# A non-local attention layer: the query convolution in two column strips, every low part on GpSimd, y turned two tiles at once

## The chip, the cores and the metric

The kernel runs on one core of a Trainium2 chip. Its time is the device time of one launch, in microseconds; a kernel's time is the median of several launches.

## The reference, cut to what matters

Two layers run one after the other over eight frames of 128 channels and 96 x 96 positions. Layer 0 is a local attention over neighbouring positions; nothing of it changes here. Layer 1 is a non-local block:

```python
g_x     = maxpool2(conv1x1(x, g_w, g_b))          # values, 64 channels, 2304 keys
theta_x = conv1x1(x, theta_w, theta_b)            # queries, 64 channels, 9216 positions
phi_x   = maxpool2(conv1x1(x, phi_w, phi_b))      # keys, 64 channels, 2304 keys
attn = softmax(einsum('bqc,bck->bqk', theta_x, phi_x))
y    = einsum('bqk,bkc->bqc', attn, g_x)
out  = conv1x1(y, W_w, W_b) * inv + (beta - mean * inv) + x
```

All arrays are fp32. To stay near fp32 accuracy on fast matmuls, the kernel splits several operands into a high part, in a short type, and a low part, the rest.

## The kernel before, in words

Layer 1 (`layer1`, from line 862) takes a frame in 18 chunks of 512 query positions (`QC`), and a chunk over 18 tiles of 128 keys (`KT`). Each engine has its own program in a block, the same loops everywhere (`chunk_loop`, then `chunk(b, g, i, u, first, last)`, with `kt` as the tile), and the engines meet at semaphores. Nothing is planned by a tool: the order is that of the code.

In slot `kt` of a chunk, TensorE computes the scores of key tile `kt` for 512 queries (`scores`, lines 1159 and 1161: a low and a high product into `st_ps`), some maximum scores of the next chunk (`max_scores`, line 1133, 20 parts in slots 0 to 12, three buffers of `mx_ps`), and the values of tile `kt - 4` (`values`, line 1176: for each of four query tiles the high and the low part of the probabilities against `v_t`). Slot 4 has no values; slot 5 has those of tiles 0 and 1, after `divide` has read the sums of the previous chunk out of `o_ps`. ScalarE turns the scores into probabilities (line 1324), into a ring of six tiles. The low part of a tile of probabilities is the fp32 value less its bf16 half (`low_parts`, line 1023): of every three tiles GpSimd makes two and VectorE one (`by_pool`), each with its own semaphore (`low_pool`, `low_dve`), and `values` waits for the one that belongs to its tile.

Single jobs sit in fixed slots and share one PSUM bank, `m_ps`:

- slots 4 to 9, the previous chunk's result: `divide` on VectorE (lines 1441 to 1450, writes `y_sb`), `turn_y` on TensorE in slot 7 (line 1184, four transposes of 128 x 64 to partitions 0 to 63), `take_y` on ScalarE (line 1310, high part, scaled), `low_y` on VectorE in slot 8 (line 1456, low part to partitions 64 to 127), `conv_out` on TensorE in slot 9 (lines 1189 and 1190), `take_z` on ScalarE (line 1315), and GpSimd's `residual` after its low part of tile 10 (line 1091), which is then stored.
- slot 11, the query convolution of the chunk after the next: `conv_q` (line 1124, one fp32 matmul of 512 columns; the weights `w_q` hold theta twice, so q comes out on both halves of the partitions), `take_q` on ScalarE (line 1300: the rounded q on all 128 partitions; line 1301: a bf16 copy on 64), `low_q` on VectorE in slot 12 (line 1419: the low part over partitions 64 to 127).
- slots 13 to 16, the maximum: `finish_max`, `max_row`, `take_max`, `low_max`. Slots 14 and 16 of the middle 12 chunks of a frame also hold a key and value convolution of the next frame (`conv_kv`, line 1140).

VectorE's order in a slot is: `divide` in slot 4, the low part of tile `kt - 1` if it is VectorE's, the maxima of the slot (line 1424), then the single job.

Of the kernel before, what the change touches and what calls it, by code (L numbers as in the profile page):

```python
# [861 lines left out]
def layer1(nc, frames, x_dram, out_dram, g_w, g_b, theta_w, theta_b, phi_w, phi_b, W_w, W_b,  # L862
# [33 lines left out]
    RING_P = 6  # L896
    POOL_LOW = 2
    LIFT = 12 * math.log(2.0)
# [3 lines left out]
    with ExitStack() as ctx:  # L902
# [20 lines left out]
        v_scale = sb("v_scale", [CI, 1])  # L923
        v_unscale = sb("v_unscale", [CI, 1])
        v_unscale_next = sb("v_unscale_next", [CI, 1])
# [50 lines left out]
        exp_done = sem("exp_done")  # L976
        low_pool = sem("low_pool")
        low_dve = sem("low_dve")
        pv_done = sem("pv_done")
# [12 lines left out]
        PER = POS // XLOADS  # L992
        CREDIT = UNROLL

        def prob_high(kt):
# [19 lines left out]
        chunk_group = [None]  # L1015

        def by_pool(kt):
            return kt % 3 < POOL_LOW

        def low_parts(eng, kt, g, done):  # L1020

            eng.wait_ge(exp_done, g * KT + (kt + 1))
            eng.tensor_tensor(probs_low[:, kt % RING_P, :], probs[:, kt % RING_P, :], prob_high(kt),  # L1023
                              ALU.subtract).then_inc(done, 1)

# [57 lines left out]
        def _(pool):  # L1083
# [11 lines left out]
            def chunk(b, g, i, u, first, last):  # L1095
                before = (u + UNROLL - 1) % UNROLL
                for kt in range(KT):
                    if by_pool(kt):
                        low_parts(pool, kt, g, low_pool)
                    if kt == 10 and not first:  # L1100
                        residual(b, g - 1, chunk.before(i, u), before)
# [12 lines left out]
        def _(pe):  # L1114
# [7 lines left out]
            def conv_q(slot, j, u):  # L1122

                pe.matmul(m_ps[:, :], w_q[:, :],  # L1124
                          x_sb[:, bass.ds(slot, 1), bass.ds(j * QC, QC)].rearrange("p a n -> p (a n)"),
                          start=True, stop=True).then_inc(q_done, 1)

# [36 lines left out]
            def values(kt, g):  # L1164

                if by_pool(kt):
                    pe.wait_ge(low_pool, g * (KT * POOL_LOW // 3) + (kt // 3 * POOL_LOW + kt % 3 + 1))
                else:
                    pe.wait_ge(low_dve, g * (KT * (3 - POOL_LOW) // 3)
                               + (kt // 3 * (3 - POOL_LOW) + kt % 3 - POOL_LOW + 1))  # L1170
                for q in range(QT):
                    o = o_ps[:, q // 2, (q % 2) * VW:(q % 2 + 1) * VW]
                    pairs = [(o, prob_high(kt), v_t[:, kt, :]),
                             (o[:, 0:LO], probs_low[:, kt % RING_P, :], v_t[:, kt, 0:LO])]
                    for n, (out, part, v) in enumerate(pairs if q < QT - 1 else pairs[::-1]):
                        mm = pe.matmul(out, part[:, q * P:(q + 1) * P], v,  # L1176
                                       start=(kt == 0 and q % 2 == 0 and n == 0), stop=(kt == KT - 1 and n == 1),
                                       skip_group_check=True)
                mm.then_inc(pv_done, 1)

            def turn_y(g, more=()):
                wait_apart(pe, (zeroed, 7), [(y_ready, g + 1), *more])
                for q in range(QT):
                    mm = pe.transpose(m_ps[0:CI, q * P:(q + 1) * P], y_sb[:, q, :], ident[:, :])
                mm.then_inc(yt_done, 1)
# [100 lines left out]
        def _(act):  # L1286
# [11 lines left out]
            def take_q(u, g):  # L1298
                act.wait_ge(q_done, g + 1)
                act.activation(q_hl[:, u, :], m_ps[:, :], ACT.Identity, bias=B_Q)  # L1300
                act.activation(q_mx[0:CI, u, :], m_ps[0:CI, :], ACT.Identity, bias=B_Q[0:CI]).then_inc(q_copied, 1)

# [5 lines left out]
            def take_y(g):  # L1308
                act.wait_ge(yt_done, g + 1)
                act.activation(y_hl[0:CI, :], m_ps[0:CI, :], ACT.Copy, scale=v_unscale[:, :]).then_inc(yt_copied, 1)  # L1310

# [50 lines left out]
            def start():  # L1362
# [6 lines left out]
                take_v(1)  # L1369
                act.copy(v_unscale[:, :], v_unscale_next[:, :])  # L1370
                take_q(1, 1)
                take_max(0, 0)

            def end(b):
# [5 lines left out]
                act.wait_ge(yt_low, g + 1)  # L1380
                act.copy(v_unscale[:, :], v_unscale_next[:, :])
                take_z(UNROLL - 1, g)
# [5 lines left out]
        def _(dve):  # L1388
# [28 lines left out]
            def low_q(u, g):  # L1417
                dve.wait_ge(q_copied, g + 1)
                dve.scalar_tensor_tensor(q_hl[CI:P, u, :], m_ps[CI:P, :], B_Q[CI:P],
                                         q_hl[CI:P, u, :].bitcast(F32), ALU.add, ALU.subtract).then_inc(q_low, 1)  # L1420

# [32 lines left out]
            def low_y(g):  # L1454
                dve.wait_ge(yt_copied, g + 1)
                dve.scalar_tensor_tensor(y_hl[CI:P, :], m_ps[0:CI, :], v_unscale[:, :], y_hl[0:CI, :].bitcast(F32),  # L1456
                                         ALU.mult, ALU.subtract).then_inc(yt_low, 1)

# [33 lines left out]
            def chunk(b, g, i, u, first, last):  # L1492
# [3 lines left out]
                for kt in range(KT + 1):  # L1496
                    if kt == LAG - 0 and not first:
                        divide(g - 1)
                    if kt > 0 and not by_pool(kt - 1):
                        low_parts(dve, kt - 1, g, low_dve)  # L1500
                    if kt < KT:
# [122 lines left out]
```

## Time and profile before

| | |
|---|---|
| median of 3 runs | 5481.2 us (5477.99 to 5482.51) |
| the profiled execution | 5472.88 us |
| its span | 5471.1 us |
| TensorE, matmuls | 5152.1 us busy, 94% |
| VectorE | 4736.3 us busy, 87% |
| ScalarE | 3325.0 us busy, 61% |
| GpSimd | 2869.3 us busy, 52% |
| granted clock of TensorE, mean | 0.984 |

The span is from the first to the last instruction; the execution's own time has a little around it. Engines appear as PE (TensorE matmuls), PEld (TensorE weight loads), DVE (VectorE), ACT (ScalarE), POOL (GpSimd). A matmul's row has its start and a modelled end, and neighbours overlap, so the pace of TensorE is read from start to start. "x4" after a row says how many instructions it merges. An idle time in brackets names the instruction that ended it. Layer 1 runs from about 2000 us to the end.

### The profile page before, as it was taken

To read this page: it belongs to the slowest core of one execution; us is meant where nothing else is said; L and a number is where in the kernel's file an instruction comes from. 1 tells how busy PE (TensorE), PEld (TensorE's weight loads), DVE (VectorE), ACT (ScalarE), POOL (GpSimd) and SP (SyncE) were. 2 spreads that over 40 slices of the span, in tenths; PEclk is the share of its full clock that TensorE was granted. 3 is DMA by queue.
4 is the path that set the end of the run, shared out by engine and by line. 5 is a ranking of instruction groups with operands and counts; after the bars stand their busy time and mean duration, and the time that the engine had idled before them with its cause. 6 is when DMAs were issued, how large, how long until landed. Compare 5 with 4: busy or idle time off the path is not lost.

```text
span 5471.1 us, 173036 instructions
## 1 busy us (share of the span) xinstructions
PE 5152.1 (94%) x71486; PEld 3678.7 (67%) x71486; DVE 4736.3 (87%) x10063; ACT 3325.0 (61%) x6507; POOL 2869.3 (52%) x3130
## 2 busy tenths in 40 slices
PE   4999999999999969999999999999999999999999
PEld 3777777777777746666666666666666666666666
DVE  2888888888888869999998998999999999998998
ACT  0666666666766635565565566556556556556556
POOL 1444444444444425555565565556555555555555
PEclk9999999999999979999999999999999999999999
DMA  6666666666666520001001001001001001000000
GB/s 133 124 133 133 134 129 128 128 128 133 134 129 133 115 85 11 13 13 46 13 13 47 11 13 47 13 13 46 13 13 45 13 13 47 11 13 13 13 11 15
DMA packets 620330, 330.58 MB, mean 60 GB/s; under 512 B 583995, under 2 KB 585449, under 8 KB 615273
## 3 DMA queue, kind: packets, MB, share of 16 engines
q1 hardware_dynamic: 619561, 319.60, 26.1%
q8 instruction: 571, 9.36, 0.7%
q14 instruction: 198, 1.62, 0.1%
HBM read 211.25 MB, written 108.28 MB: 58 GB/s over the span
## 4 chain that ended last, share of the span: by engine, by line
PE 34%; DVE 28%; issue 1%; ACT 1%; DMA 0%; SPq 0%; POOL 0%; POOLq 0%; ACTq 0%
DVE part_max L1424 16%; PE o_ps L1176 9%; PE st_ps L1161 6%; PE st_ps L1159 6%; PE mx_ps L1133 5%; DVE probs_low L1023 4%; PE mx_ps L1140 3%; PE m_ps L1124 2%; DVE y_sb L1450 2%; DVE y_hl L1456 2%; PE m_ps L1189 1%; PE m_ps L1155 1%; DVE o_sb L1446 1%; DVE o_sb L1441 1%; PE m_ps L1190 1%
## 5 line engine op out<-in xcount | busy, mean ns | idle before, releaser
L1023 POOL TENSOR_TENSOR probs_low<-probs 128x512 f16<-128x512 f32 x1728 | 1830.6, 1066 | 1434.6 <-ACT probs L1324 1413.6
L1324 ACT ACTIVATE probs<-st_ps 128x512 f32<-128x512 f32 x2592 | 1522.8, 594 | 879.8 <-PE st_ps L1161 859.5
L1424 DVE TENSOR_REDUCE part_max<-mx_ps 128x1 f32<-128x512 f32 (+1 forms) x2900 | 1672.1, 626 | 50.0 <-PE mx_ps L1133 39.9
L1161 PE MATMUL st_ps<-q_hl,k_hi 128*128 128x512 f32 x2592 | 1514.7, 584 | 0.0
L1176 PE MATMUL o_ps<-v_t,probs 128*128 128x129 f16 x10368 | 1328.8, 223 | 2.6 <-DVE o_sb L1446 2.3
L1176 PEld LDWEIGHTS o_ps<-v_t,probs 128*128 128x128 bf16 x10368 | 930.2, 98 | 518.2 <-issue 354.7
L1176 PE MATMUL o_ps<-v_t,probs_low 128*128 128x65 f16 x10368 | 1027.8, 193 | 0.0
L1159 PE MATMUL st_ps<-q_mx,k_lo 128*128 128x512 bf16 x2592 | 991.5, 383 | 7.2 <-DVE q_mx L1434 7.2
L1133 PE MATMUL mx_ps<-k_hi,q_hl 128*128 128x512 f32 (+1 forms) x2720 | 887.1, 382 | 27.0 <-DVE part_max L1424 26.2
L1176 PEld LDWEIGHTS o_ps<-v_t,probs_low 128*128 128x128 f16 x10368 | 860.9, 99 | 43.1 <-issue 43.1
L1023 DVE TENSOR_TENSOR probs_low<-probs 128x512 f16<-128x512 f32 x864 | 813.2, 941 | 86.0 <-ACT probs L1324 81.5
L836 POOL TENSOR_TENSOR probs_low<-probs 128x336 f16<-128x336 f32 x576 | 430.6, 748 | 805.3 <-ACT probs L668 805.3
L668 ACT ACTIVATE probs<-neg_s,lifted 128x336 f32<-128x336 f32 x576 | 331.3, 575 | 551.7 <-DVE lifted L757 539.7
L1133 PEld LDWEIGHTS mx_ps<-k_hi,q_hl 128*128 128x128 f32 x2720 | 516.5, 190 | 215.8 <-DVE part_max L1424 115.3
L1161 PEld LDWEIGHTS st_ps<-q_hl,k_hi 128*128 128x128 f32 x2592 | 498.9, 192 | 50.9 <-issue 47.7
L460 PE MATMUL s_ps<-th,q_all 128*32 128x240 f32 (+1 forms) x9216 | 454.3, 315 | 1.8 <-ACT b_all L633 1.3
L460 PEld LDWEIGHTS s_ps<-th,q_all 128*32 128x32 f32 x9216 | 242.2, 110 | 312.1 <-issue 214.0
L476 PE MATMUL y_ps<-g_far,p_t 80*32 80x192 bf16 x6912 | 317.1, 248 | 60.7 <-ACT p_t L673 58.5
L1159 PEld LDWEIGHTS st_ps<-q_mx,k_lo 128*128 128x128 bf16 x2592 | 252.7, 97 | 139.6 <-issue 116.2
L673 ACT COPY p_t<-t_high_ps 96x512 bf16<-96x512 bf16 x576 | 329.4, 572 | 14.9 <-PE t_high_ps L549 9.8
L831 POOL TENSOR_TENSOR f_rgb<-f_relu,rgb_mask 110x128 f32<-110x128 f32 x576 | 333.1, 578 | 0.0
L754 DVE CUSTOM_DVE_ANT_0 neg_s<-s_ps,mask 128x336 f32<-128x336 f32 x576 | 290.9, 505 | 40.1 <-PE s_ps L460 29.5
(167 smaller groups left out, 8464.2 us busy)
## 6 DMA issues: line engine op xcount, KB each, us to landing
g_far<-layer_g SPq DMA_DIRECT2D x96, 720.0 KB, 6.1
g_near<-layer_g SPq DMA_DIRECT2D x96, 432.0 KB, 4.8
x_rows<-in_x_dram SPq DMA_DIRECT2D x96, 384.0 KB, 5.6
layer_out<-z_row SPq DMA_DIRECT2D x96, 384.0 KB, 6.5
x_sb<-layer_out SPq DMA_DIRECT2D x32, 1152.0 KB, 9.2
out_dram<-res SPq DMA_DIRECT2D x144, 256.0 KB, 2.0
layer_g<-g_parts SPq DMA_DIRECT2D x96, 288.0 KB, 3.2
gr_win<-rgb_fields_padded SPq DMA_DIRECT2D x480, 33.5 KB
```

What stands on the lines that cost most here:

```text
L460: mm = pe.matmul(s_ps[j * STRIP:(j + 1) * STRIP, ct % 2, at:end], q_all[:, r % R2, c0:c0 + STRIP_COLS, :].rearrange("p c f -> p (c f)"), t ...
L668: act.activation(probs[:, ct % RP, :], neg_s[:, ct % 2, :], ACT.Exp, bias=lifted[:, ct % 2:ct % 2 + 1], scale=-1.0, accum_out=sums[:, ct:c ...
L673: act.copy(p_t[:, n % 2, :, :], th_ps[0:KB, 0:BLOCKS * P].rearrange("p (k q) -> p k q", q=P)).then_inc(t_act, 1)
L831: pool.tensor_tensor(f_rgb[:, ct, :], f_relu[:, ct % 2, :], rgb_mask[:, :], ALU.mult).then_inc(f_ready, 1)
L836: pool.tensor_tensor(probs_low[:, ct % RP, :], probs[:, ct % RP, :], high(probs[:, ct % RP, :]), ALU.subtract).then_inc(low_ready, 1)
L1023: eng.tensor_tensor(probs_low[:, kt % RING_P, :], probs[:, kt % RING_P, :], prob_high(kt), ALU.subtract).then_inc(done, 1)
L1133: pe.matmul(mx_ps[:, at % MX, 0:width], q_hl[:, u, (part // SUBS) * P:(part // SUBS + 1) * P], keys[:, key:key + width], start=True, stop= ...
L1159: pe.matmul(st_ps[:, kt % 2, :], k_lo[:, kt * P:(kt + 1) * P], q_mx[:, u, :], start=True, stop=False)
L1161: pe.matmul(st_ps[:, kt % 2, :], k_hi[:, kt * P:(kt + 1) * P], q_hl[:, u, :], start=False, stop=True).then_inc(st_done, 1)
L1176: mm = pe.matmul(out, part[:, q * P:(q + 1) * P], v, start=(kt == 0 and q % 2 == 0 and n == 0), stop=(kt == KT - 1 and n == 1), skip_group ...
L1324: act.activation(probs[:, kt % RING_P, :], st_ps[:, kt % 2, :], ACT.Exp).then_inc(exp_done, 1)
L1424: dve.tensor_reduce(part_max[:, part:part + 1], mx_ps[:, at % MX, 0:min(SUB, KEYS - part % SUBS * SUB)], AX.X, ALU.max).then_inc(mx_reduce ...
```

## The change

It has three parts. The query convolution becomes two matmuls of 256 columns: the first half of the chunk's positions goes against the first 64 columns of weights to partitions 0 to 63, the second half to partitions 64 to 127, both in columns 0 to 255 of `m_ps`. ScalarE takes each half to its place in `q_hl`; VectorE makes the low part of each half on the opposite partitions and also the bf16 copy `q_mx`. All 18 low parts of a chunk are GpSimd's, with one semaphore. The transposes of y take two query tiles at once (128 x 128), so that two come out on the upper and two on the lower partitions, and the high and low parts of y are taken in two operations each; `v_unscale` is held on 128 partitions for that.

```diff
+        q_halves = tuple((slice(n * CI, (n + 1) * CI), slice(n * QC // 2, (n + 1) * QC // 2)) for n in range(2))
+        def y_tiles(half):
+            return y_hl[half, :].rearrange("p (m odd q) -> p m odd q", odd=2, q=P)
+        def turned(half):
+            return m_ps[half, 0:QC // 2].rearrange("p (m q) -> p m q", q=P)
...
@@ gpsimd, chunk @@
-                    if by_pool(kt):
-                        low_parts(pool, kt, g, low_pool)
+                    pool.wait_ge(exp_done, g * KT + (kt + 1))
+                    pool.tensor_tensor(probs_low[:, kt % RING_P, :], probs[:, kt % RING_P, :], prob_high(kt),
+                                       ALU.subtract).then_inc(low_done, 1)
@@ tensor, conv_q @@
-                pe.matmul(m_ps[:, :], w_q[:, :],
-                          x_sb[:, bass.ds(slot, 1), bass.ds(j * QC, QC)].rearrange("p a n -> p (a n)"),
-                          start=True, stop=True).then_inc(q_done, 1)
+                for n in range(2):
+                    mm = pe.matmul(m_ps[n * CI:(n + 1) * CI, 0:QC // 2], w_q[:, n * CI:(n + 1) * CI],
+                                   x_sb[:, slot, j * QC + n * QC // 2:j * QC + (n + 1) * QC // 2],
+                                   start=True, stop=True, skip_group_check=True)
+                mm.then_inc(q_done, 1)
@@ tensor, values @@
-                if by_pool(kt):
-                    pe.wait_ge(low_pool, g * (KT * POOL_LOW // 3) + (kt // 3 * POOL_LOW + kt % 3 + 1))
-                else:
-                    pe.wait_ge(low_dve, g * (KT * (3 - POOL_LOW) // 3)
-                               + (kt // 3 * (3 - POOL_LOW) + kt % 3 - POOL_LOW + 1))
+                pe.wait_ge(low_done, g * KT + kt + 1)
@@ tensor, turn_y @@
-                for q in range(QT):
-                    mm = pe.transpose(m_ps[0:CI, q * P:(q + 1) * P], y_sb[:, q, :], ident[:, :])
+                for q in range(0, QT, 2):
+                    mm = pe.transpose(m_ps[:, q // 2 * P:(q // 2 + 1) * P],
+                                      y_sb[:, q:q + 2, :].rearrange("p q c -> p (q c)"), ident[:, :])
@@ scalar, take_q and take_y @@
-                act.activation(q_hl[:, u, :], m_ps[:, :], ACT.Identity, bias=B_Q)
-                act.activation(q_mx[0:CI, u, :], m_ps[0:CI, :], ACT.Identity, bias=B_Q[0:CI]).then_inc(q_copied, 1)
+                for half, some in q_halves:
+                    q = act.activation(q_hl[half, u, some], m_ps[half, 0:QC // 2], ACT.Identity, bias=B_Q[half])
+                q.then_inc(q_copied, 1)
...
-                act.activation(y_hl[0:CI, :], m_ps[0:CI, :], ACT.Copy, scale=v_unscale[:, :]).then_inc(yt_copied, 1)
+                for odd in range(2):
+                    half = slice(odd * CI, (odd + 1) * CI)
+                    y = act.activation(y_tiles(half)[:, :, odd, :], turned(half), ACT.Copy, scale=v_unscale[half, :])
+                y.then_inc(yt_copied, 1)
@@ vector, low_q and low_y @@
-                dve.scalar_tensor_tensor(q_hl[CI:P, u, :], m_ps[CI:P, :], B_Q[CI:P],
-                                         q_hl[CI:P, u, :].bitcast(F32), ALU.add, ALU.subtract).then_inc(q_low, 1)
+                for (half, some), (other, _) in zip(q_halves, q_halves[::-1]):
+                    dve.scalar_tensor_tensor(q_hl[other, u, some], m_ps[half, 0:QC // 2], B_Q[half],
+                                             q_hl[half, u, some].bitcast(F32), ALU.add, ALU.subtract)
+                    low = dve.tensor_scalar(q_mx[0:CI, u, some], m_ps[half, 0:QC // 2], B_Q[half], None, ALU.add)
+                low.then_inc(q_low, 1)
...
-                dve.scalar_tensor_tensor(y_hl[CI:P, :], m_ps[0:CI, :], v_unscale[:, :], y_hl[0:CI, :].bitcast(F32),
-                                         ALU.mult, ALU.subtract).then_inc(yt_low, 1)
+                for odd in range(2):
+                    half, other = slice(odd * CI, (odd + 1) * CI), slice((1 - odd) * CI, (2 - odd) * CI)
+                    low = dve.scalar_tensor_tensor(y_tiles(other)[:, :, odd, :], turned(half), v_unscale[half, :],
+                                                   y_tiles(half)[:, :, odd, :].bitcast(F32), ALU.mult, ALU.subtract)
+                low.then_inc(yt_low, 1)
@@ vector, chunk @@
-                    if kt > 0 and not by_pool(kt - 1):
-                        low_parts(dve, kt - 1, g, low_dve)
```

## Rows read from the trace of the kernel before

**Rows 1.** The page: busy time, share of the span, instructions, by engine.

```profile
PE 5152.1 (94%) x71486; PEld 3678.7 (67%) x71486; DVE 4736.3 (87%) x10063; ACT 3325.0 (61%) x6507; POOL 2869.3 (52%) x3130
```

**Rows 2.** Busy time of one chunk: length, engines (instructions), clock, DMA share, GB/s.

```profile
3199.70:3223.37 23.67, 23.11 (x221) 16.20 (x219) 21.46 (x37) 13.69 (x24) 13.67 (x13) 1.00 0.03 13
```

**Rows 3.** Waits of layer 1: us in total, times, longest us.

```profile
PEld mx_ps L1133 <- DVE part_max L1424: 133.5, 326, 1.7
```

**Rows 4.** Groups of layer 1, shapes apart: busy us, mean ns, idle before.

```profile
L1424 DVE TENSOR_REDUCE part_max<-mx_ps 128x1 f32<-128x512 f32 x2320 | 1489.6, 680 | 50.0 <-PE mx_ps L1133 39.9
...
L1023 DVE TENSOR_TENSOR probs_low<-probs 128x512 f16<-128x512 f32 x864 | 813.2, 941 | 86.0 <-ACT probs L1324 81.5
...
L1424 DVE TENSOR_REDUCE part_max<-mx_ps 128x1 f32<-128x256 f32 x580 | 238.9, 412 | 0.0
L1091 POOL TENSOR_TENSOR res<-z_sb,x_sb 128x512 f32<-128x512 f32 x144 | 182.5, 1267 | 71.9 <-ACT z_sb L1315 71.9
```

**Rows 5.** TensorE in order of time, one chunk: start, us, instruction, idle before.

```profile
3202.48 0.50 PE L1133 MATMUL mx_ps<-k_hi,q_hl 128*128 128x256 f32 x2
...
3203.14 0.22 PE L1176 MATMUL o_ps<-v_t,probs 128*128 128x129 f16 x1
...
3206.49 0.39 PE L1133 MATMUL mx_ps<-k_hi,q_hl 128*128 128x256 f32 x1 [0.24 <-DVE part_max L1424]
...
3208.39 0.60 PE L1184 MATMUL m_ps<-ident,y_sb 128*64 128x128 f32 x4
3208.83 0.38 PE L1159 MATMUL st_ps<-q_mx,k_lo 128*128 128x512 bf16 x1
...
3209.27 0.39 PE L1133 MATMUL mx_ps<-k_hi,q_hl 128*128 128x512 f32 x1
...
3211.51 0.50 PE L1189 MATMUL m_ps<-y_hl,w_out_hi 128*128 128x512 f32 x1 [0.33 <-DVE y_hl L1456]
...
3214.46 1.08 PE L1124 MATMUL m_ps<-x_sb,w_q 128*128 128x512 f32 x2
3215.37 0.38 PE L1159 MATMUL st_ps<-q_mx,k_lo 128*128 128x512 bf16 x1
```

**Rows 6.** VectorE in order of time, the same chunk.

```profile
3202.47 0.68 DVE L1023 TENSOR_TENSOR probs_low<-probs 128x512 f16<-128x512 f32 x1
3203.07 1.02 DVE L1424 TENSOR_REDUCE part_max<-mx_ps 128x1 f32<-128x256 f32 x2
3204.00 0.42 DVE L1441 COPY o_sb<-o_ps 128x256 f32<-128x256 f32 x1
...
3210.72 0.74 DVE L1456 SCALAR_TENSOR_TENSOR y_hl<-m_ps,v_unscale,y_hl 64x512 fp32r<-64x512 f32 x1
```

**Rows 7.** Spread of two lines in layer 1: duration ns min/median/max.

```profile
L1023 POOL TENSOR_TENSOR probs_low<-probs x1696: 1032/1040/2230, 2101.6 to 5457.4; 128x512 f16<-128x512 f32 x189
L1023 DVE TENSOR_TENSOR probs_low<-probs x849: 672/998/1577, 2099.6 to 5458.3; 128x512 f16<-128x512 f32 x170
...
L1450 DVE TENSOR_TENSOR y_sb<-o_sb,o_rec x142: 424/928/1253, 2111.5 to 5462.4; 128x256 f32<-128x256 f32 x142
```

**Rows 8.** ScalarE in order of time, the same chunk.

```profile
3209.03 0.68 ACT L1310 ACTIVATE y_hl<-m_ps,v_unscale 64x512 fp32r<-64x512 f32 x1 [0.70 <-PE m_ps L1184]
```

**Rows 9.** TensorE in layer 0 around strips of 32 columns.

```profile
1000.67 0.30 PE L480 MATMUL y_ps<-gr_win,f_rgb 110*32 110x64 f32 x8
1000.89 0.43 PE L549 MATMUL t_high_ps<-ident,probs 128*96 128x128 bf16 x4
...
1001.71 0.81 PE L424 MATMUL mc_ps<-x_rows,w_ph 128*128 128x384 f32 x2
...
1002.04 0.49 PE L424 MATMUL mc_ps<-x_rows,w_ph 128*128 128x384 f32 x1
1002.45 0.78 PE L460 MATMUL s_ps<-th,q_all 128*32 128x240 f32 x16
1003.05 0.27 PE L476 MATMUL y_ps<-g_far,p_t 80*32 80x192 bf16 x4
```

More of the change, by code:

```diff
@@ L896, in layer1 @@
     RING_P = 6
-    POOL_LOW = 2
     LIFT = 12 * math.log(2.0)
@@ L923, in layer1 @@
         v_scale = sb("v_scale", [CI, 1])
-        v_unscale = sb("v_unscale", [CI, 1])
+        v_unscale = sb("v_unscale", [P, 1])
         v_unscale_next = sb("v_unscale_next", [CI, 1])
@@ L976, in layer1 @@
         exp_done = sem("exp_done")
-        low_pool = sem("low_pool")
-        low_dve = sem("low_dve")
+        low_done = sem("low_done")
         pv_done = sem("pv_done")
@@ L1015, in layer1 @@
         chunk_group = [None]
[L1017 to L1024, printed above, removed]
         def chunk_loop(eng, chunk):
@@ L1369, in start @@
                 take_v(1)
-                act.copy(v_unscale[:, :], v_unscale_next[:, :])
+                for half in range(2):
+                    act.copy(v_unscale[half * CI:(half + 1) * CI, :], v_unscale_next[:, :])
                 take_q(1, 1)
@@ L1380, in end @@
                 act.wait_ge(yt_low, g + 1)
-                act.copy(v_unscale[:, :], v_unscale_next[:, :])
+                for half in range(2):
+                    act.copy(v_unscale[half * CI:(half + 1) * CI, :], v_unscale_next[:, :])
                 take_z(UNROLL - 1, g)
```

## The prediction

> **What bounds the kernel now.** I read the page's busy shares first, then the busy time of one attention chunk, then the waits, then the instructions of that chunk in order of time, and last the same kind of instruction in layer 0. TensorE is busy 94% of the span and VectorE 87%, GpSimd 52% [rows 1]. Layer 0 isn't touched, so everything happens in layer 1: eight frames of 18 chunks.
>
> The chunk that I work on runs from the first score matmul of key tile 1 at 3199.70 to the same one of the next chunk at 3223.37: 23.67 us, with TensorE 23.11, VectorE 21.46, GpSimd 13.67 us busy and the clock at 1.00, the 2.4 GHz level [rows 2]. So TensorE is the bound, by its own columns, and VectorE is so near that any burst on it makes TensorE late. Busy time hides such stalls, because matmuls overlap in the record; the waits show them. TensorE's weight loads stand 133.5 us behind VectorE's partial maxima in all [rows 3]. In the chunk these are two places. In tile 6 the score matmul that needs the third maximum buffer starts at 3206.49, as VectorE has only then finished `divide` and one more maximum [rows 5]; and the output convolution starts at 3211.51, which is 3210.72 + 0.74, the low half of y, and 0.05 for the semaphore [rows 5, 6]. The change can win in two ways: fewer column passes on TensorE, and less work on VectorE ahead of these two places. It can lose on GpSimd, which takes all low parts.
>
> **The low parts.** VectorE gives up six low parts a chunk, 864 in all with a mean of 941 ns [rows 4], or 5.6 us a chunk. It gains two subtractions that are halved in two (`low_q`, `low_y`) and two conversions of q to bf16. Halved operations are not in the trace. Their bounds: a 64x512 one takes 0.74 [rows 6], so a 64x256 one lies between half of that (0.37) and all of it. Maxima show 680 ns for 512 columns and 412 for 256 [rows 4], that is 1.05 ns a column; by this slope 0.48. Neighbours overlap by about 0.04 (2320 maxima of 680 ns are busy for 1489.6 us [rows 4]), so a pair takes 0.91. So VectorE's load grows by 0.17 for y and about 0.9 for q, and ends near 21.5 - 5.6 + 1.1 = 17 us of a chunk.
>
> GpSimd then has 18 low parts and the residual: 18 x 1.04 (its median) + 1.27 = 20.0 us [rows 4, 7], in a chunk that will last about 22.7. On average it keeps up. In bursts: its queue is in order, and behind a late low part stand the next low parts and the residual, for which TensorE's values and the store wait. Slots of a tile are shorter than 1.04 only for tiles without extra work, and the residual adds 1.27 after tile 10; together about 1.7 us behind. The values of a tile are used four slots after its scores. Four slots near 1.1 us, less 1.24 from scores to the end of the exponential, less 1.04 for the low part, leave about 2.1 us. So I cost the move at nothing for TensorE; if the cover is gone, each microsecond over is one lost per chunk.
>
> What comes instead on VectorE? `divide` starts at 3204.00 today, because a low part at 3202.47 holds up the two maxima of tile 3 at 3203.07 [rows 6]. The maxima's matmuls start at 3202.48 [rows 5], the smaller one takes about 0.3, so its reduction can start at 3202.83 and the second ends near 3203.85; with the usual overlap `divide` starts at 3203.78. The last value matmul of the previous chunk ends at 3203.14 + 0.22 = 3203.36 [rows 5] and is not late. So the whole chain, and with it the matmul at 3206.49, comes 0.22 us earlier, though VectorE loses 5.6 us. The rest of that stall stays: about 0.3 us for the chain of `divide` itself, whose multiplication (y_sb) takes 928 ns in the median and 424 at the least [rows 7]. Bounds: 0 (the low part was not what held it) to 0.5 (the stall goes altogether). I take 0.22.
>
> Here the Trainium skill bears on a step. The y_sb row shows the spread 424 to 1253 ns [rows 7]. "GPSIMD Engine Reference", section Key points, says that GpSimd contends with VectorE for SBUF when VectorE's instruction has two SBUF inputs. By that rule the multiplication will nearly always meet GpSimd now and stay at the slow end, while the new operations of VectorE, which read PSUM and at most one SBUF tile, cost neither side anything; without the rule the chain could be 0.5 shorter, and the sum 68 us lower.
>
> **The turn of y.** Four transposes become two. They start at 3208.39 and the next score matmul at 3208.83 [rows 5], 0.11 us each. The new ones stream as many columns, over weights twice as wide. If the width costs nothing, TensorE wins 0.22 us a chunk, straight on the path; if it costs double, nothing. I take 0.22, since the pace of the rows goes with the columns that are streamed.
>
> **The path of y.** ScalarE's copy takes 0.68 [rows 8]; as two of 256 columns I take 0.83 (bounds 0.68 and 1.36), VectorE's low part 0.91 (bounds 0.74 and 1.49). Call the start of tile 8 zero (3208.83 today). ScalarE begins 0.20 after and ends at 1.03 at the pair's price. VectorE must first reduce tile 8's maximum, whose matmul starts at 0.44 and takes 0.39 [rows 5]: reduction from 0.88 to 1.51. So ScalarE's pair is hidden, even near its upper bound. The low part ends at 2.42, and the output convolution starts at 2.47. Today it starts at 3211.51 - 3208.83 = 2.68: VectorE works off a queue that the low part of tile 5 left. Gain 0.21, bounds +0.38 and -0.37. TensorE itself would be there at about 2.20, so a stall of 0.27 stays.
>
> **The query convolution.** Today two passes of 512 columns (the fp32 product is made in two): 3214.46 to 3215.37 [rows 5], 0.91 us. After: two strips of 64 output columns, each with 256 columns in two passes. No 64-column strip is in the trace; the nearest are the 32-column strips of layer 0, also fp32 with 128 rows. Sixteen records, four strips x (240 + 96) columns x two passes, take from 1002.45 to the next group at 1003.05 [rows 9]: 0.60 us for 672 columns of one strip, 0.89 ns each; one after another the 2688 columns would take 2.3 at the 0.86 ns of the L424 pass (0.33 for 384 columns). So strips run side by side, both passes included. Going in costs 0.08 (1002.04 + 0.33 = 1002.37, first strip 1002.45); coming out 0.09 (the last of the eight L480 records starts near 1000.75, its 64 columns take 0.05, the next group starts at 1000.89) [rows 9]. The sum: 2 x 256 x 0.89 = 0.46, + 0.08 + 0.09 = 0.63. Gain 0.28. Bounds: everything perfectly overlapped and no switch, 0.44 (gain 0.47); strips one after another, 4 x 0.22 + 0.17 = 1.05 (loss 0.14).
>
> The two switches are what a rule of the Trainium skill warns of: "TensorEngine Tiling (Array Packing)", section Key Properties, says that changing the tiling mode drains TensorE. The trace agrees, 0.08 and 0.09 us. Its table gives up to 2x for outputs of 64 columns; by that alone it would be 0.46 us, and the sum 24 us lower.
>
> q's way to its use grows: VectorE's `low_q` now has four operations, 1.6 us against 0.8, from about 1.8 to 3.5 us after tile 12's scores (3215.37), then the final maximum. TensorE wants that for the maximum row in slot 15, at 4.3 us in a middle chunk and at 3.6 in one without a key/value convolution. So it is just covered; at full price for each operation (3.0) it would stall 0.5 to 1.2 us. I cost it at nothing.
>
> **The sum.** A chunk with a predecessor: 0.22 (maxima) + 0.22 (turn) + 0.21 (path of y) + 0.28 (convolution) = 0.93 us. The first chunk of a frame has no y to turn: 0.28. Eight frames: 8 x (17 x 0.93 + 0.28) = 129 us. For the last chunk, where VectorE has more besides, 0.5 us a frame, an estimate between 0 and 1: 4 us. The profiled execution took 5472.9 us (span 5471.1), so 5472.9 - 133 = 5339.9. The median of the runs, 5481.2, stands 8.3 above that execution, and the forecast for the median is 5348 us, 2.4% less.
>
> **Rivals.**
> The strips don't overlap as in layer 0 (two strips of 64, where it had four of 32; the order of the passes could make it 3 instead of 2 passes long): for it speaks only that no such strip is in the trace. 0.42 us a chunk, 144 chunks: 60 us, 5408; with three passes 29 us, 5377.
> VectorE's relief is worth more: both stalls go, another 0.3 + 0.27 us in 136 chunks, 78 us: 5270. For it speaks that VectorE falls to 17 of 22.7 us; against it that both stalls are chains of latency, not load.
> The halved operations cost nearly what whole ones do: the path of y then loses 0.37 instead of winning 0.21, 79 us: 5427.
> The other side: GpSimd becomes the bound. It needs 18 low parts at over (22.7 - 1.27) / 18 = 1.19 us. It runs from 1032 up to 2230 ns today [rows 7], and VectorE's low parts go from 672 alone to a median of 998 beside it, so the two do slow each other. At 1.30 a chunk lasts 24.7 us, 1.0 more than today, 136 us over 136 chunks: 5617. Against it: the operations that collide leave VectorE with this very change.
>
> **How the numbers follow.** The forecast 0.60; strips serial 0.14; both stalls gone 0.10; dear halves 0.08; GpSimd bound 0.06; a mishap of another kind that eats the gain 0.02. Likeliest 5348. The range: the likeliest case alone spans 5315 to 5380; down towards the third case 5290, up over the strips' case 5415. Left out are the deeper part of the third case, the upper half of the fourth, and the fifth. A measurement tells 0.2%, 11 us, from nothing. Faster by more 0.91, within 0.03, slower 0.06.
>
> **What would show it.** Right: the convolution's records start as pairs a few ns apart and the next score matmul follows the first after about 0.63; two transposes with 0.22 to the next matmul; the maximum matmul of tile 6 still waits about 0.3 us for VectorE, and the output convolution about 0.27; GpSimd near 88% busy in a chunk with no long wait of the values behind it; chunks of 22.7 us. Wrong: starts of the strips 0.2 us or more apart, weight loads of the values waiting for GpSimd over 0.3 us a chunk, a y_hl pair over 1.2 us, or score matmuls behind the maximum row.

## The result and the profile after

The changed kernel takes 5421.3 us in the median of four runs (5409.5 to 5424.9), the kernel before 5481.9: a ratio of 0.9886 (0.9868 to 0.9903). It is 1.1% faster, where 2.4% were forecast; 5421 lies above the range. The profiled execution has a span of 5407.8 us. Its page (busy time, the chain by engine, the costliest group), beside [rows 1]:

```profile
PE 5047.5 (93%) x70922; PEld 3623.0 (67%) x71490; DVE 4302.8 (80%) x9781; ACT 3358.3 (62%) x6660; POOL 3730.5 (69%) x3994
...
PE 46%; DVE 15%; issue 1%; POOL 1%; ACT 0%; DMA 0%; SPq 0%; POOLq 0%; ACTq 0%
...
L1098 POOL TENSOR_TENSOR probs_low<-probs 128x512 f16<-128x512 f32 x2592 | 2695.3, 1062 | 525.4 <-ACT probs L1327 481.1
```

VectorE has lost 434 us and GpSimd won 861; TensorE, though, has only 105 us less. One middle chunk, to be read as [rows 2]:

```profile
3439.09:3462.19 23.10, 22.46 (x216) 15.84 (x218) 18.55 (x34) 13.89 (x25) 19.78 (x20) 1.00 0.04 13
```

It runs from tile 0's scores and not tile 1's. It lasts 23.10 us and not 22.7. VectorE is at 18.55 (forecast 17), GpSimd at 19.78 of 23.10. The table below is worked out from the traces: the mean time from the high score matmul of one tile to that of the next (line 1161 before, 1163 after), slot by slot. "middle" are the 96 chunks with a key/value convolution, "edge" 32 without, "first" and "last" the eight first and last chunks of the frames.

```
slot            0    1    5    6    7    9    11   14   15   17    chunk
middle before  1.04 1.28 1.76 1.43 1.75 2.24 2.23 1.44 1.25 0.81   23.66
middle after   1.03 1.27 1.63 1.56 1.54 2.18 1.97 1.44 1.25 0.81   23.11
edge before    1.04 1.28 1.87 1.26 1.75 2.21 2.30 0.81 1.25 1.06   22.67
edge after     1.04 1.28 1.63 1.28 1.54 2.17 1.97 0.81 1.81 0.98   22.31
first before   1.31 1.59 2.01 0.93 1.28 1.16 2.20 0.81 1.25 0.85   20.93
first after    1.31 1.73 1.63 0.93 1.28 1.16 1.98 0.81 1.81 0.85   21.11
last before    1.05 1.28 1.83 1.74 1.75 1.95 2.53 1.29 1.80 9.32   32.83
last after     1.05 1.28 1.63 0.95 1.54 2.18 1.96 1.29 1.79 10.25  32.20
```

So layer 1 gives back 12 x 0.55 + 4 x 0.36 - 0.18 + 0.63 = 8.5 us a frame, 68 in all; forecast were 133. (By the medians the gain is 61. Layer 0, which is the same in both, is not the same from execution to execution: layer 1's first score matmul comes at 2039 us before and at 2044 after, and in the kernels below between 2037 and 2061. So parts are compared by slots of layer 1 besides whole times.)

TensorE in order of time, in that chunk, to be read beside [rows 5]:

```profile
3446.91 0.38 PE L1135 MATMUL mx_ps<-k_hi,q_hl 128*128 128x256 f32 x1 [0.36 <-DVE part_max L1432]
...
3448.80 0.39 PE L1182 MATMUL m_ps<-ident,y_sb 128*128 128x128 f32 x2
3449.03 0.38 PE L1161 MATMUL st_ps<-q_mx,k_lo 128*128 128x512 bf16 x1
...
3451.67 0.50 PE L1188 MATMUL m_ps<-y_hl,w_out_hi 128*128 128x512 f32 x1 [0.28 <-DVE y_hl L1466]
...
3454.52 0.22 PE L1174 MATMUL o_ps<-v_t,probs 128*128 128x129 f16 x1
3454.67 0.65 PE L1125 MATMUL m_ps<-x_sb,w_q 128*64 128x256 f32 x4
3455.26 0.39 PE L1161 MATMUL st_ps<-q_mx,k_lo 128*128 128x512 bf16 x1
```

The turn is two transposes, and the next score matmul follows the first after 0.23 us (0.44 before). The convolution's four records, two strips by two passes, take 0.59 us from the first start to the next score matmul, where 0.91 stood. The value matmul ahead of it starts 0.15 us before and not 0.06: that is the switch into the tiling, which the Trainium skill ("TensorEngine Tiling (Array Packing)", section Key Properties) calls a drain, and the trace agrees with 0.09. But the output convolution still waits 0.28 us for VectorE, and tile 6's maximum matmul 0.36. VectorE in the same stretch, beside [rows 6]:

```profile
3443.21 1.02 DVE L1432 TENSOR_REDUCE part_max<-mx_ps 128x1 f32<-128x256 f32 x2 [0.24 <-PE mx_ps L1135]
3444.15 0.41 DVE L1449 COPY o_sb<-o_ps 128x256 f32<-128x256 f32 x1
...
3445.14 1.11 DVE L1458 TENSOR_TENSOR y_sb<-o_sb,o_rec 128x256 f32<-128x256 f32 x1
3446.17 3.48 DVE L1432 TENSOR_REDUCE part_max<-mx_ps 128x1 f32<-128x512 f32 x6
3449.91 0.69 DVE L1432 TENSOR_REDUCE part_max<-mx_ps 128x1 f32<-128x512 f32 x1 [0.25 <-PE mx_ps L1135]
3450.63 0.98 DVE L1466 SCALAR_TENSOR_TENSOR y_hl<-m_ps,v_unscale,y_hl 64x256 fp32r<-64x256 f32 x2
```

`divide` starts 0.94 after the smaller of two reductions begins, with nothing but these ahead of it: in the chunk's own time it is 0.27 us earlier than before (5.03 against 5.30 us after tile 0's scores). But its multiplication takes 1.11 us where it took 0.93, and the next operation starts 7.05 after tile 0's scores, against 7.06. The reason is GpSimd's low part of tile 4, which lies at the same place in both kernels. The multiplication before and that low part, then the low part after:

```profile
3204.91 0.93 DVE L1450 TENSOR_TENSOR y_sb<-o_sb,o_rec 128x256 f32<-128x256 f32 x1
```

```profile
3204.52 1.04 POOL L1023 TENSOR_TENSOR probs_low<-probs 128x512 f16<-128x512 f32 x1
```

```profile
3444.93 1.04 POOL L1098 TENSOR_TENSOR probs_low<-probs 128x512 f16<-128x512 f32 x1
```

The multiplication ends 0.28 us after the low part in both: 3205.84 against 3205.56 before, 3446.25 against 3445.97 after. So it does not matter that it starts earlier inside that low part. On average over the middle chunks the low part ends 6.86 us after tile 0's scores and the multiplication 7.14, in both kernels.

The pair for y takes 0.98, not 0.91.

The waits of the whole of layer 1 (us in total, times, longest):

```profile
PEld o_ps L1174 <- POOL probs_low L1098: 144.1, 508, 2.3
...
PEld mx_ps L1135 <- DVE part_max L1432: 120.8, 272, 0.9
...
PE m_ps L1188 <- DVE y_hl L1466: 54.0, 144, 2.1
...
PE o_ps L1174 <- POOL probs_low L1098: 16.9, 8, 2.1
...
PE m_ps L1157 <- DVE neg_max L1437: 15.4, 39, 0.4
```

GpSimd's late low parts stop weight loads 508 times, 0.28 us each, or 1.0 us a chunk. The prediction had called over 0.3 us a chunk a sign of being wrong, but little of it reaches the matmuls: TensorE itself waits for low parts eight times, once at each frame's end, 16.9 us in all. The last line has 39 waits behind `finish_max`, a place where the prediction had put nothing.

### The profile page after: what moved, and what is told of

Its sections match the earlier page's. It is cut to its first block, busy times and chain, and to the rows that moved or that the text cites. A ratio compares the mean times of both kernels' runs of the same rounds, so it can differ in the third digit from the quotient of the medians.

```text
span 5407.8 us, 173211 instructions
## 1 busy us (share of the span) xinstructions
PE 5047.5 (93%) x70922; PEld 3623.0 (67%) x71490; DVE 4302.8 (80%) x9781; ACT 3358.3 (62%) x6660; POOL 3730.5 (69%) x3994
## 4 chain that ended last, share of the span: by engine, by line
PE 46%; DVE 15%; issue 1%; POOL 1%; ACT 0%; DMA 0%; SPq 0%; POOLq 0%; ACTq 0%
PE o_ps L1174 12%; PE st_ps L1163 11%; PE mx_ps L1135 9%; PE st_ps L1161 6%; DVE part_max L1432 6%; PE mx_ps L1142 3%; DVE y_hl L1466 3%; DVE y_sb L1458 2%; PE m_ps L1125 2%; PE m_ps L1188 1%; PE m_ps L1157 1%; DVE o_sb L1454 1%; DVE q_hl L1425 1%; DVE o_sb L1449 1%; DVE q_mx L1427 1%
## 5 line engine op out<-in xcount | busy, mean ns | idle before, releaser
L1098 POOL TENSOR_TENSOR probs_low<-probs 128x512 f16<-128x512 f32 x2592 | 2695.3, 1062 | 525.4 <-ACT probs L1327 481.1
L1432 DVE TENSOR_REDUCE part_max<-mx_ps 128x1 f32<-128x512 f32 (+1 forms) x2900 | 1723.4, 632 | 476.7 <-PE mx_ps L1135 471.2
L1174 PE MATMUL o_ps<-v_t,probs 128*128 128x129 f16 x10368 | 1330.0, 223 | 16.9 <-POOL probs_low L1098 16.9
L1161 PE MATMUL st_ps<-q_mx,k_lo 128*128 128x512 bf16 x2024 | 774.4, 383 | 3.2 <-DVE q_mx L1442 3.2
L772 DVE TENSOR_TENSOR y_sb<-y_ps,factor 128x256 f32<-128x256 f32 x576 | 244.5, 424 | 95.4 <-PE y_ps L480 79.6
```

The source lines that it names most:

```text
L1098: pool.tensor_tensor(probs_low[:, kt % RING_P, :], probs[:, kt % RING_P, :], prob_high(kt), ALU.subtract).then_inc(low_done, 1)
L1161: pe.matmul(st_ps[:, kt % 2, :], k_lo[:, kt * P:(kt + 1) * P], q_mx[:, u, :], start=True, stop=False)
L1174: mm = pe.matmul(out, part[:, q * P:(q + 1) * P], v, start=(kt == 0 and q % 2 == 0 and n == 0), stop=(kt == KT - 1 and n == 1), skip_group ...
L1432: dve.tensor_reduce(part_max[:, part:part + 1], mx_ps[:, at % MX, 0:min(SUB, KEYS - part % SUBS * SUB)], AX.X, ALU.max).then_inc(mx_reduce ...
```

## The experiments

**One part at a time.** Each of three kernels takes one part of the change alone, the fourth the changed kernel without the low parts' move.

```diff
 conv_alone: before, with conv_q, take_q and low_q of the changed kernel
 low_alone:  before, with
+                    pool.tensor_tensor(probs_low[...], probs[...], prob_high(kt), ALU.subtract).then_inc(low_done, 1)
-                    if kt > 0 and not by_pool(kt - 1):
-                        low_parts(dve, kt - 1, g, low_dve)
 turn_alone: before, with turn_y, take_y and low_y of the changed kernel
 shared_low: the changed kernel, with by_pool, low_pool and low_dve as before
```

conv_alone. 

> The kernel before with only the query convolution changed (two strips of 64 columns, ScalarE's and VectorE's halves, q's bf16 copy on VectorE). My theory, that the parts lean on each other through VectorE's queue: slot 11 shrinks from 2.23 to 1.97 us in all 144 chunks (37 us), but VectorE, which still makes six low parts, now also has 1.2 us more for q; in the chunks without key/value convolution the maximum row in slot 15 waits about 0.6 us, and other slots lose a little: 5465 to 5480 us, 0 to 0.3% faster than before. Rival, that the parts simply add: 0.26 x 144 = 37 us, 5444.

Measured 5519.3 us, 1.0067 (1.005 to 1.0083) of before: slower, where my theory had it up to 0.3% faster. Slot 11 is 2.02 (1.97 expected), but slot 15 goes from 1.25 to 1.50 in middle and to 2.01 in edge chunks, and slot 17 there from 1.06 to 1.56. The rival, that parts add, falls. VectorE is 90% busy in this kernel and in shared_low, more than in the others; that edge chunks also lose 0.28 us in slots 0 and 1 I hadn't expected, and it was not followed further.

low_alone. 

> The kernel before with only the low parts moved, all 18 on GpSimd. My theory: the y_sb multiplication gets longer beside GpSimd (about 1.1 us for 0.93) and eats what divide wins by starting earlier, so slot 6 gives nothing; slot 5 gives 0.13 and the path of y, with its single 0.74 us operation and no queue ahead of it, 0.37; each frame's end costs 0.9: 0.5 x 136 - 7 = 60 us, about 5420 us. Rival, that VectorE's relief is worth nothing by itself and the result's gain comes from the convolution and the turn: 5480. Rival, that GpSimd holds the values back: slower than 5490.

Measured 5414.2 us, 0.987 (0.9854 to 0.9887). Middle chunks: slot 5 1.63, slot 6 1.51 (before 1.43), slot 9 1.94 (before 2.24); a frame's end 10.46. My theory's time holds to 6 us, which is in part luck: it had 0.5 us in every chunk, and the middle chunks gain 0.36 (23.66 to 23.30), the edge chunks 1.09 (22.67 to 21.58). Both rivals fall: VectorE's relief alone is worth as much as the whole change.

turn_alone. 

> The kernel before with only y turned two tiles at once (and its halved copies). My theory: slot 7 shrinks by 0.22 us, but the output convolution in slot 9 hangs on VectorE, which starts the low half of y when its queue lets it and then takes 0.98 in two pieces instead of 0.74; TensorE's gain is lost in the wait and 0.24 us more: about 0.24 x 136 = 33 us slower, 5510 us. Rival, that the turn's gain stands: 0.22 x 136 = 30 us faster, 5452.

Measured 5522.2 us, 1.0064 (1.0047 to 1.0081). My theory's direction holds (5510 expected), the rival falls. Slot 7 is 1.54, slot 9 2.68 where 2.24 stood: 0.21 won, 0.44 lost. What the transposes save is lost in the wait for the low half of y, which is 53.2 us over layer 1 before (128 times), here 113.4 us over layer 1, where the changed kernel has 54.0 (above):

```profile
PE m_ps L1200 <- DVE y_hl L1474: 113.4, 143, 2.1
```

shared_low. 

> The changed kernel with the low parts shared as before (two of three on GpSimd), so convolution and turn together. My theory: the two losses of conv_alone and turn_alone on VectorE's queue add up: about 5500 us, slower than before by 0.4%, and the low parts on GpSimd are what lets the other two pay: worth 80 us in the changed kernel, more than alone. Rival, additive parts: 5482 - 37 - 30 = 5415, and the low parts worth nothing.

Measured 5541.2 us, 1.0103 (1.0079 to 1.0128). It is slower than before, as my theory has it, but by 59 us and not 20, and the low parts are worth 120 us here, not 80. Convolution and turn together cost 59 us while VectorE makes low parts, and on top of low_alone they give nothing that can be told from noise (5421.3 against 5414.2, intervals that overlap). So in the change as made, two of three parts give nothing.

**The multiplication beside GpSimd.** The first takes the collision away, the second moves the same operation two slots.

```diff
 mul_psum
-                dve.tensor_tensor(y_sb[:, :, :], o_sb[:, :, :],
+                dve.tensor_tensor(y_sb[:, :, :], m_ps[:, 0:QT * CI].rearrange("p (q c) -> p q c", c=CI),
 late_mul (in VectorE's chunk, ahead of the slot's maxima)
+                    if kt == 6 and not first:
+                        scale_y(g - 1)      # the wait for o_copied and the multiplication, taken out of divide
```

mul_psum. 

> The changed kernel, but the multiplication that ends divide reads another PSUM bank (m_ps) in place of the sum in SBUF, so that it has one SBUF input and not two. It leaves out the value sum: y is not the attention's. It takes the suspected collision with GpSimd away and leaves the count of operations. My theory: that operation falls from about 1.0 us to 0.42, slot 6 from 1.56 to below 1.0 us in the middle chunks, and the path of y moves with it: 0.6 us in 136 chunks, about 5340. Rival, that the gain on VectorE was lost elsewhere (the maxima's matmuls, the end of the previous values): slot 6 stays near 1.5, 5415.

Measured 5336.3 us, 0.9732 (0.9712 to 0.9752). Slot 6 is 0.93 in middle and edge chunks: no stall is left. The spread of the multiplication (ns, min/median/max), in the changed kernel and in mul_psum:

```profile
L1458 DVE TENSOR_TENSOR y_sb<-o_sb,o_rec x144: 424/1106/1177, 2071.2 to 5398.7; 128x256 f32<-128x256 f32 x144
```

```profile
L1458 DVE TENSOR_TENSOR y_sb<-m_ps,o_rec x144: 423/424/425, 2073.1 to 5322.9; 128x256 f32<-128x256 f32 x144
```

Reading PSUM for one of its two inputs, it takes 424 ns every time; with two SBUF inputs 1106 in the median, and in the changed kernel 424 only in the eight cases where GpSimd is idle. This is the step that failed: `divide` starts earlier, as forecast, but its last operation ends with GpSimd's low part and grows by 0.18 us. "GPSIMD Engine Reference", section Key points, of the Trainium skill says that the two contend when VectorE's instruction has two SBUF inputs, and the trace agrees with 1106 against 424.

late_mul. 

> The changed kernel with the multiplication of y_sb moved two slots later on VectorE, behind the maxima of slots 4 and 5. Nothing is left out. My theory: the stall in slot 6 goes (1.56 to about 1.0), but VectorE has the same work between divide and the low half of y, so that this starts only 0.1 to 0.3 us sooner and slot 9 grows by most of it: 0.2 us in 136 chunks, about 5395. Rival, that the two stalls are apart: 0.55 us in the middle chunks, 5360. Rival, that turn_y now waits for y_sb: no gain.

Measured 5344.1 us, 0.9747 (0.973 to 0.9763): the rival "the two stalls are apart" comes nearest, my theory falls. It gives 77 us. The spread, and VectorE and GpSimd in a middle chunk of late_mul:

```profile
L1460 DVE TENSOR_TENSOR y_sb<-o_sb,o_rec x144: 424/426/930, 2078.4 to 5324.0; 128x256 f32<-128x256 f32 x144
```

```profile
3416.24 0.41 DVE L1449 COPY o_sb<-o_ps 128x256 f32<-128x256 f32 x1
...
3416.78 0.42 DVE L1454 TENSOR_TENSOR o_sb<-o_sb,o_ps 128x256 f32<-128x256 f32 x1
3417.11 1.88 DVE L1432 TENSOR_REDUCE part_max<-mx_ps 128x1 f32<-128x512 f32 x3
3418.91 0.43 DVE L1460 TENSOR_TENSOR y_sb<-o_sb,o_rec 128x256 f32<-128x256 f32 x1
```

```profile
3413.68 5.38 POOL L1098 TENSOR_TENSOR probs_low<-probs 128x512 f16<-128x512 f32 x5
3419.34 2.04 POOL L1098 TENSOR_TENSOR probs_low<-probs 128x512 f16<-128x512 f32 x2 [0.28 <-ACT probs L1327]
```

The multiplication now starts at 3418.91, only 0.15 before GpSimd's five low parts end (3413.68 + 5.38 = 3419.06), and takes 0.43: again it ends 0.28 after them. And slot 9 stays 2.18, the same as in the changed kernel: the low half of y doesn't wait for a queue that began at `divide`, as I had thought, but for the maximum of its own slot, which comes a fixed time after tile 8's scores. A stall taken away ahead of it is won in full.

**q's way to the maximum row, and the turn once more.**

```diff
 short_q_act
-                    low = dve.tensor_scalar(q_mx[0:CI, u, some], m_ps[half, 0:QC // 2], B_Q[half], None, ALU.add)
+            def short_q(u, g):       # ScalarE, slot 13
+                act.wait_ge(q_copied, g + 1)
+                for half, some in q_halves:
+                    act.activation(q_mx[0:CI, u, some], q_hl[half, u, some].bitcast(F32), ACT.Copy)
 short_q_no_turn: besides, turn_y, take_y and low_y as in the kernel before
```

short_q_act. 

> The changed kernel with q's bf16 copy made by ScalarE in slot 13 out of q_hl, so that VectorE's low_q has two operations and not four. My theory: slot 15 of the chunks without key/value convolution falls from 1.81 back to 1.25 us; 5 chunks a frame: 22 us, about 5398. Rival, that the wait is for ScalarE or for the final maximum: slot 15 stays.

Measured 5394.2 us, 0.9831 (0.9815 to 0.9848), 27 us less than the changed kernel and as my theory has it; slot 15 of edge and first chunks is 1.25 again. The changed kernel shows the wait, TensorE first and then VectorE, in an edge chunk:

```profile
3366.27 0.58 PE L1163 MATMUL st_ps<-q_hl,k_hi 128*128 128x512 f32 x1
...
3367.61 0.60 PE L1157 MATMUL m_ps<-ident,neg_max 128*1 128x128 f32 x4 [0.39 <-DVE neg_max L1437]
```

```profile
3364.33 1.02 DVE L1432 TENSOR_REDUCE part_max<-mx_ps 128x1 f32<-128x512 f32 x2 [0.68 <-PE mx_ps L1135]
3365.39 0.48 DVE L1425 SCALAR_TENSOR_TENSOR q_hl<-m_ps,cols,q_hl 64x256 fp32r<-64x256 f32 x1
3365.88 0.48 DVE L1427 TENSOR_SCALAR q_mx<-m_ps,cols 64x256 bf16<-64x256 f32 x1
3366.37 0.49 DVE L1425 SCALAR_TENSOR_TENSOR q_hl<-m_ps,cols,q_hl 64x256 fp32r<-64x256 f32 x1
3366.78 0.49 DVE L1427 TENSOR_SCALAR q_mx<-m_ps,cols 64x256 bf16<-64x256 f32 x1
3367.29 0.17 DVE L1437 TENSOR_REDUCE neg_max<-part_max 128x4 f32<-128x20 f32 x1
```

The maximum row follows tile 15's scores after 1.34 us, and tile 12's (low product at 3363.44) after 4.17. On VectorE the four operations of q run from 3365.39 to 3367.27, 1.9 us where one of 0.76 stood, and the final maximum behind them; it ends at 3367.46, and TensorE starts at 3367.61.

short_q_no_turn. 

> As short_q_act, and the turn of y undone (four transposes, one copy and one low half). My theory: the turn is worth nothing, since the halves on VectorE cost what the transposes save: slot 7 goes up by 0.21 and slot 9 down by 0.24: the same as short_q_act within 5 us. Rival, that the turn is worth its 0.21 in 136 chunks: 28 us slower than short_q_act.

Measured 5387.4 us, 0.9823 (0.9807 to 0.984): 7 us less than short_q_act, with intervals that overlap. Slot 7 goes from 1.54 to 1.75 and slot 9 from 2.18 to 1.94. The turn, as it stands in the change, is worth nothing.

**The path of y, and all of it together.**

```diff
 early_low_y (VectorE's chunk)
+                    if kt == 8 and not first:
+                        low_y(g - 1)
                     if kt < KT:
                         for part in parts_of(kt):
                             reduce_max(part, uses + used, at + used)
                             used += 1
-                    if kt == 8 and not first:
-                        low_y(g - 1)
 all_moved: early_low_y + late_mul + short_q_act, and in each frame's last chunk
+        BY_DVE = (14, 17)
+        def by_pool(kt, g):
+            return not (g % CHUNKS == CHUNKS - 1 and kt in BY_DVE)
 all_moved_no_turn, all_moved_no_conv: the same without that part of the change
```

early_low_y. 

> The changed kernel with VectorE's low half of y moved ahead of the maxima of slot 8 (it came behind them). Nothing is left out. My theory: what holds the output convolution is the order on VectorE and the pair's 0.98 us: the pair can start when ScalarE's pair ends, about 1.1 after tile 8's scores and not 1.57, so slot 9 falls from 2.18 to about 1.7 us: 0.45 in 136 chunks, 61 us, 5360. Rival, that ScalarE's two copies are as late as the maximum: slot 9 stays above 2.1.

Measured 5364.5 us, 0.9792 (0.9776 to 0.9809). Slot 9 is 1.76, and the low half of y starts 1.16 us after tile 8's high scores on average, where it was 1.58. So that part of the output convolution's wait was the order on VectorE.

all_moved. 

> The changed kernel with four edits together: y_sb's multiplication in slot 6 (late_mul), q's bf16 copy on ScalarE (short_q_act), the low half of y ahead of slot 8's maxima (early_low_y), and the low parts of tiles 14 and 17 of each frame's last chunk back on VectorE. If the gains add (77, 27, 61 and 7 us, the last from slot 17 of the last chunk, 10.25 back to 9.3): 5250. If the second and third stalls lean on the same time of VectorE: 5300.

Measured 5249.2 us (5244.6 to 5252.4), 0.958 (0.9564 to 0.9596): the gains add. The time is within 1 us of the forecast, and within 4 us of the sum with the 57 us that early_low_y measured in place of 61; so close an agreement is in part luck, as these times scatter by several us. This kernel beats both. Its page (busy time and chain), one middle chunk, and VectorE around the low half of y:

```profile
PE 4989.6 (95%) x70922; PEld 3626.2 (69%) x71490; DVE 4068.2 (78%) x9505; ACT 3453.5 (66%) x6952; POOL 3670.2 (70%) x3978
...
PE 60%; issue 1%; DVE 0%; ACT 0%; DMA 0%; SPq 0%; POOL 0%; POOLq 0%; ACTq 0%
```

```profile
3369.51:3391.54 22.03, 22.03 (x216) 15.85 (x218) 16.72 (x32) 14.60 (x27) 19.59 (x20) 1.00 0.03 13
```

```profile
3379.99 0.98 DVE L1491 SCALAR_TENSOR_TENSOR y_hl<-m_ps,v_unscale,y_hl 64x256 fp32r<-64x256 f32 x2 [0.52 <-ACT y_hl L1332]
3381.00 2.22 DVE L1455 TENSOR_REDUCE part_max<-mx_ps 128x1 f32<-128x512 f32 x4
```

A middle chunk is 22.03 us, all of it TensorE's; VectorE has left the chain, in which it had 15% after the change. The low half of y now waits for ScalarE and not behind the maximum. A frame's end is 9.39 us. In the changed kernel it was 10.25, for two reasons that the trace shows, GpSimd first, then VectorE:

```profile
2453.91 4.35 POOL L1098 TENSOR_TENSOR probs_low<-probs 128x512 f16<-128x512 f32 x2 [0.82 <-ACT probs L1327]
```

```profile
2454.28 3.08 DVE L1491 SCALAR_TENSOR_TENSOR k_lo<-kv_raw,cols,k_next 64x2304 bf16<-64x2304 f32 x1 [0.35 <-PE st_ps L1163]
2458.88 0.42 DVE L1449 COPY o_sb<-o_ps 128x256 f32<-128x256 f32 x1 [1.52 <-PE o_ps L1174]
```

Two low parts take 4.35 us, the second of them while VectorE's k_lo, again with two SBUF inputs, runs for 3.08 us (its mean before the change is 2.60); the values wait for it, and then `divide` waits 1.52 us for the values. The longest low part of the whole run shows the same:

```profile
L1098 POOL TENSOR_TENSOR probs_low<-probs x2592: 1036/1042/3307, 2045.7 to 5393.9; 128x512 f16<-128x512 f32 x200
```

In all_moved k_lo takes 2.60 again in every frame. That the move of two low parts alone repairs this was not run by itself, but the other three edits, each alone, leave the frame's end at 10.49 (late_mul), 10.41 (short_q_act) and 10.57 (early_low_y).

all_moved_no_turn. 

> As all_moved, with the turn of y undone. My theory: once the path of y no longer ends last, the turn's 0.21 us stands in full: 28 us slower than all_moved. Rival: still the same, as in short_q_no_turn.

Measured 5267.8 us, 0.9613 (0.9593 to 0.9633): the turn is now worth 19 us, two thirds of its 28. Slot 7 rises by 0.21 and slot 9 still falls from 1.76 to 1.69, which is 0.14 in 136 chunks, also 19. The intervals of the two kernels just touch (0.9596 and 0.9593), so the amount is rough.

all_moved_no_conv. 

> As all_moved, with the query convolution as before (one strip, q's bf16 copy by ScalarE out of PSUM). My theory: once q's way no longer ends last in slot 15, the convolution's 0.26 us stands in all 144 chunks: 37 us slower than all_moved. Rival: the two differ by less than 10 us.

Measured 5287.0 us, 0.9648 (0.9632 to 0.9664): the convolution is worth 38 us. Its slot (2.20 against 1.97) says 33 for 144 chunks, and layer 1 of the two profiled executions differs by 29.

## Why the prediction was wrong

The sign and the parts that lie on TensorE itself were right: the turn was put at 0.22 and slot 7 shows 0.21; the convolution at 0.28, and slot 11 shows 0.26 (middle), 0.22 to 0.57 elsewhere. Some of that is VectorE's relief: with the low parts' move in both kernels the slot goes from 2.19 (low_alone) to 1.97, so the strips themselves give 0.22. The strips run side by side, as layer 0 had shown [rows 9]. What failed was what VectorE makes of its relief, and one term set at nothing. The missing 65 us (133 less 68) by steps:

- **Maxima, put at 0.22 us.** The failed step is that "the whole chain, and with it the matmul at 3206.49, comes 0.22 us earlier". `divide` did start 0.27 earlier, but its multiplication grew from 0.93 to 1.11 us, because its end hangs on GpSimd's low part of tile 4 and not on its own start: 7.14 us after tile 0's scores in both kernels. The prediction named the collision, and said that the operation would "stay at the slow end", but it took a fixed length (928 ns in the median [rows 7]) for what is a wait for a fixed end. Slots 5 and 6 together give 0.00 in middle chunks: 0.22 x 96 = 21 us. mul_psum shows the cause, by taking one SBUF input away, with 0.6 us a middle chunk besides for whoever removes it. The edge chunks gave 0.22, the forecast's size by luck: there GpSimd's low part itself ends 0.23 us earlier on average (6.60 against 6.83).
- **Path of y, put at 0.21.** Slot 9 gives 0.06. VectorE's pair takes 0.98, since the two don't overlap (3450.63 + 0.98, one of 0.48 and one of 0.49), where 0.91 was assumed from the maxima's overlap; and it starts 1.60 (3450.63 less 3449.03) and not 1.51 after tile 8's scores. 0.15 x 128 = 19 us (the last chunks are counted below). The pair's length is inside the bounds that were given; the value taken was at their favourable side.
- **q's way to the maximum row, put at nothing.** The sum had it "just covered" in edge chunks, on 1.6 us for the four operations. Its own price, four times 0.48 less three overlaps of 0.04, is 1.80, and the final maximum, 0.17, came on top of the 3.5 us that it compared with 3.6. They take 1.9, from 1.95 to 3.83 after tile 12's scores, and the row starts at 4.17. Slot 15 shows 0.56 in 40 chunks: 22 us, and short_q_act gives 27 back. The full-price bound was 0.5 us in middle chunks and 1.2 in edge ones; measured are 0.00 and 0.56, and the range did not take the bound in.
- **The last chunk, put at +0.5 us beyond 0.93.** It gives 0.63 in all: slots 6 and 11 give more, the frame's end takes 0.93. (1.43 - 0.63) x 8 = 6 us. That GpSimd would make the last low parts one after another, beside k_lo, was not considered.

That is 68 us for 65. Of the rivals, "the halved operations cost nearly what whole ones do" was nearest in its place, but at 484 ns they cost what the slope said; it was the missing overlap and the number of them in q's way that counted. "GpSimd becomes the bound" didn't come: its low part has a median of 1042 ns, and its mean, 1062, is far from 1.19.

There is a wider fault. Each term was priced at its own place, and two of them stand on TensorE (turn, convolution) but also lengthen VectorE's share of the same chain (halves for y, four operations for q). The prediction did not ask what they are worth without the low parts' move. turn_alone and conv_alone, both slower than before, show it.

## What to carry to other kernels

A saving on the engine that is busiest is worth nothing where the next engine pays for it inside the same chain: split an operation in two only where its engine isn't the last to arrive. Before work is moved to GpSimd, list VectorE's operations with two SBUF inputs and look at where the GpSimd operation that each one meets ends: here an earlier start inside it won nothing, and a start near its end or in a gap won 77 us. And a term that is "just covered" belongs in the range with its bound: here small reorderings on engines that are not the bound (the multiplication two slots later, y's low half ahead of a maximum, q's copy on ScalarE, two low parts back) took the changed kernel from 5421 to 5249 us, 3.2%, more than the change itself.

## What the runs showed of the hardware

- Two 64-column strips of an fp32 matmul run at once, both passes: four records, of which each two start 0.01 us apart, in 0.59 us, with 0.09 us more to enter the tiling.
- VectorE's 128x256 product of two SBUF tiles takes 424 ns alone and 1106 in the median beside GpSimd; with one input in PSUM it takes 424 always. It isn't slowed but held: in all 136 cases of the changed kernel where it starts inside a GpSimd subtraction, it ends 0.28 us after that one, whatever its start.
- The one that starts first is not held. In the last chunks of the kernel before, the product starts 0.02 us ahead of a low part (2395.49 and 2395.51) and takes 0.43, and the low part takes 1.31 instead of 1.04. A low part held in this way ends 0.90 us after VectorE's operation, also beside k_lo, where it takes 3307 ns.
- VectorE's operations on 64 partitions overlap only sometimes. Of the four for q, started at 3365.39, 3365.88, 3366.37 and 3366.78 with 0.48 to 0.49 each, only the last two overlap (0.08): they alone read the same half of the partitions and write the same half. Both operations for y change halves and don't overlap. What decides it was not tested.
